# Feed-forward stage of a two-attention network as one block: gating between shared-expert steps, rows gathered by one-hot slot tables

### What does this kernel compute?

```python
gates = sigmoid(xf @ Wg)                       # 4096 x 8
vals, idx = top_k(gates, 2); vals = vals / vals.sum(axis=-1, keepdims=True)
w = zeros((T, E)).at[arange(T)[:, None], idx].add(vals)
shared = silu(xf @ Ws1) * (xf @ Ws3) @ Ws2     # 256 -> 512 -> 256, every token
h = silu(einsum('td,edf->tef', xf, We1)) * einsum('td,edf->tef', xf, We3)
routed = einsum('tef,efd,te->td', h, We2, w)   # 8 experts, two per token
out = (shared + routed) / 3
```

### What was edited?

The two blocks become one. Tokens are taken in pairs of tiles (256), so there are 64 shared steps of 256 tokens by 128 hidden columns, and the down product of a step is issued two steps later. The statistics, normalisation, transposes and gate logits of pair q+1 to q+4 are issued between the first 16 steps, with the gate weights as weights and 256 token columns moving. Prefix sums come from three products with triangular and "earlier" matrices. A table "token of slot" is built from 64 products of one-hot rows (GpSimd) with one-hot tiles (VectorE). The normalised rows are stored once, in token order, and GpSimd gathers each slot tile with an indirect DMA four tiles ahead. The weights of experts 1 and 2 are loaded during the shared steps, over pairs already used. There are 71 slot tiles instead of 72, and attention A writes 2 x 128 blank rows instead of 2 x 9216.

```diff
@@ attention A
-                for rows_d in slot_rows:
-                    sp.dma_start(rows_d[bass.ts(i, 2 * P), :].rearrange("(a p) n -> p a n", p=P),
-                                 blank[:].unsqueeze(1).broadcast_to([P, 2, ROW])).then_inc(blanks_filled, 16)
@@ constants
-SLOT_TILES = TOP * TILES + E
-GT = 4
+SLOT_TILES = TOP * TILES + E - 1
+GT = 2
@@ sync
-                for r in range(4):
-                    sp.wait_ge(scattered[r], 16 * TOP * (TILES // 4))
-                for r in range(3):
-                    sp.dma_start(x_t[:, r, :], rows_d[r * P:(r + 1) * P, :]).then_inc(x_loaded[r], 16)
-                sp.wait_ge(b_ps, STEPS)
-                for e in range(1, SLOTS):
-                    load_expert(sp, e)
+                if t == 18:
+                    store_rows()
+                    signal_expert(0)
@@ gpsimd
-                        pool.indirect_dma_start(out=rows_d[:, :],
-                                                out_offset=bass.IndirectOffsetOnAxis(ap=slots[:, k, t:t + 1], axis=0),
-                                                in_=xn_all[:, t, :], in_offset=None).then_inc(scattered[t % 4], 16)
+            for j in range(HOTS):
+                hot_rows(j)
+            def get_rows(s, r):
+                number = ids[:, s:s + 1] if isinstance(s, int) else ids[:, bass.ds(s, 1)]
+                wait_apart(pool, x_ps, s - 3)
+                wait_apart(pool, w_chosen, s - 3)
+                if not isinstance(s, int) or s >= 4:
+                    wait_apart(pool, x_loaded[r], 4 * (s - r))
+                nc.gpsimd.tensor_copy(idx_get[:, r, :], number).then_inc(idx_get_ready, 1)
+                wait_apart(pool, idx_get_ready, s + 1)
+                pool.indirect_dma_start(out=x_t[:, r, :], out_offset=None, in_=rows_d[:, :],
+                                        in_offset=bass.IndirectOffsetOnAxis(ap=idx_get[:, r, :], axis=0))\
+                    .then_inc(x_loaded[r], 16)
+            with pool.Fori(1, QUADS - 2) as m:
+                for r in range(4):
+                    get_rows(4 * m + r + 4, r)
+                    add_y(4 * m + r, r)
@@ scalar
+            for q in range(STEPS):
+                silu_shared(q)
+                if q < PAIRS:
+                    copy_logits(q)
+                if q + 3 < PAIRS:
+                    normalise(q + 3)
+                if q + 2 < PAIRS:
+                    high(q + 2)
+                high_of_hid(q)
...
+                if q == 6 * KF + 2:
+                    act.wait_ge(b_ps, 6 * KF)
+                    load_expert(act, 1)
...
+            act.wait_ge(b_ps, STEPS)
+            load_expert(act, 3)
-                    load_x(r + 3, (r + 3) % 4)
@@ vector
+            for q in range(STEPS):
+                shared_hid(q)
+                if q + 4 < PAIRS:
+                    mean_and_var(q + 4)
+                if q + 2 < PAIRS:
+                    low(q + 2)
...
+                if 30 <= q < 52:
+                    for j in range(3 * (q - 30), min(3 * (q - 29), HOTS)):
+                        hot_tiles(j)
...
+                low_of_hid(q)
+            def hot_tiles(j):
+                k, t = j % TOP, j // TOP
+                wait(dve, placed_ps, j - RH + 1)
+                nc.vector.tensor_scalar(hot_tile[:, j % RH, 0:TABLE], tile_no[:], in_tile[:, k, t:t + 1],
+                                        from_row[:, k, t:t + 1], ALU.is_equal, ALU.mult).then_inc(hot_tile_ready, 1)
+                nc.vector.tensor_scalar(hot_tile[:, j % RH, TABLE:2 * TABLE], tile_no[:], in_tile[:, k, t:t + 1],
+                                        float(TILES - t), ALU.is_equal, ALU.mult).then_inc(hot_tile_ready, 1)
@@ tensor
+            for q in range(STEPS):
+                if q + 2 < PAIRS:
+                    transpose_tokens(q + 2)
+                shared_step(q)
+                if q < PAIRS:
+                    turn_logits(q)
+                if q + 1 < PAIRS:
+                    gate_logits(q + 1)
...
+                if 31 <= q < 53:
+                    for j in range(3 * (q - 31), min(3 * (q - 30), HOTS)):
+                        place_tokens(j)
+            def shared_step(q):
+                wait(pe, gate_ready, q)
+                shared_up(q, SHARED_GATE, 0, a_ps)
+                wait(pe, hid_ready, q)
+                shared_up(q, SHARED_UP, FF, b_ps)
+                if q >= LAG:
+                    shared_down(q - LAG)
```

More of the change, by code:

```diff
@@ L244, in _ @@
             sp.wait_ge(blank_ready, 1)
-            fill_tiles = slot_rows[0].shape[0] // P
-            for rows_d in slot_rows:
-                sp.dma_start(rows_d[2 * TILES * P:fill_tiles * P, :].rearrange("(a p) n -> p a n", p=P),
-                             blank[:].unsqueeze(1).broadcast_to([P, fill_tiles - 2 * TILES, ROW]))\
-                    .then_inc(blanks_filled, 16)
+            for rows_d in token_rows:
+                sp.dma_start(rows_d[T:T + P, :], blank[:]).then_inc(blanks_filled, 16)
             store_v(0, 0, 0)
@@ L287, in _ @@
         def _(pool):
[L288 to L291, removed]
+            nc.gpsimd.memset(blank[:], 0.0).then_inc(blank_ready, 1)
             nc.gpsimd.memset(ident[:], 0.0).then_inc(ident_zeroed, 1)
@@ L1395 @@
 KF = FF // P
-SLOT_TILES = TOP * TILES + E
-QUADS = SLOT_TILES // 4
-GT = 4
[L1399 to L1403, removed]
+SLOT_TILES = TOP * TILES + E - 1
+TABLE = SLOT_TILES + 1
+QUADS = TABLE // 4
+GT = 2
+PAIRS = TILES // GT
+STEPS = PAIRS * KF
+PAIR = GT * P
+LAG = 2
+HOTS = TOP * TILES
+WEIGHT, FIRST_SLOT = D, D + TOP
+ROW = D + TOP + 1
 SLOTS = 4
@@ new lines, in build_ffn @@
+        logits_T = sb("logits_T", [E, 2, PAIR])
+        gates = sb("gates", [P, TILES, E])
+        below = sb("below", [P, P])
+        ones = sb("ones", [P, P])
+        rank8 = sb("rank8", [P, E])
+        rank8_i = sb("rank8_i", [P, E], I32)
+        slot_no = sb("slot_no", [P, TABLE])
+        slot_no_i = sb("slot_no_i", [P, TABLE], I32)
+        tile_no = sb("tile_no", [P, TABLE])
+        tile_no_i = sb("tile_no_i", [P, TABLE], I32)
+        row_no = sb("row_no", [P, P])
+        row_no_i = sb("row_no_i", [P, P], I32)
@@ new lines, in build_ffn @@
+        part_no = sb("part_no", [P, 1])
+        part_no_i = sb("part_no_i", [P, 1], I32)
+        pad_no = sb("pad_no", [P, 1])
+        before = sb("before", [P, E, E])
+        top = sb("top", [P, TOP, TILES])
+        pick = sb("pick", [P, TOP, TILES, E])
+        first = sb("first", [P, TILES])
+        hot = sb("hot", [P, TOP, TILES, E])
+        mask = sb("mask", [P, TILES, E])
+        counts = sb("counts", [P, 2, P])
+        places = sb("places", [P, TILES, E])
+        n_tiles = sb("n_tiles", [P, E])
@@ new lines, in build_ffn @@
+        n_int = sb("n_int", [P, E], I32)
+        spread = sb("spread", [P, E, E])
+        starts = sb("starts", [P, E])
+        ends = sb("ends", [P, E])
+        ends_int = sb("ends_int", [1, E], I32)
+        slot_f = sb("slot_f", [P, TOP, TILES])
+        slot_i = sb("slot_i", [P, TOP, TILES], I32)
+        in_tile = sb("in_tile", [P, TOP, TILES])
+        of_row = sb("of_row", [P, TOP, TILES])
+        from_row = sb("from_row", [P, TOP, TILES])
+        ids_f = sb("ids_f", [P, TABLE])
+        ids = sb("ids", [P, TABLE], U32)
@@ new lines, in build_ffn @@
+        tile_ge = sb("tile_ge", [1, TABLE, E - 1])
+        tile_e_f = sb("tile_e_f", [1, TABLE + 6])
+        quad_f = sb("quad_f", [1, QUADS + 1])
+        quad_experts = sb("quad_experts", [1, QUADS + 1], I32)
+        idx_get = sb("idx_get", [P, 4, 1], U32)
+        idx_add = sb("idx_add", [P, 4, 1], U32)
+        w_sel = sb("w_sel", [P, 4, 3])
+        x_r = sb("x_r", [P, 4, D])
+        gate = sb("gate", [P, 2, FF])
+        hid = sb("hid", [P, 2, FF])
+        hid_T_parts = [sb(f"hid_T_{part}", [P, 2, FF], F32R) for part in ("high", "low")]
@@ new lines, in build_ffn @@
+        B = [ctx.enter_context(nc.psum_tensor(tag + f"bank{i}", [P, 512], F32)) for i in range(8)]
+        x_t = late[:, 0:4 * ROW].rearrange("p (r n) -> p r n", r=4)
+        y_t = late[:, 4 * ROW:4 * ROW + 4 * D].rearrange("p (r n) -> p r n", r=4)
+        earlier = late[:, 0:2 * NW].rearrange("p (h n) -> p h n", h=2)
+        apart_i = late[:, 2 * NW:4 * NW].bitcast(I32).rearrange("p (h n) -> p h n", h=2)
+        apart_low = late[:, 4 * NW:6 * NW].bitcast(I32).rearrange("p (h n) -> p h n", h=2)
@@ new lines, in build_ffn, with s_raw @@
+        hot_row = late_r[:, 0:RH * P].rearrange("p (r n) -> p r n", r=RH)
+        hot_tile = late_r[:, RH * P:RH * (P + 2 * TABLE)].rearrange("p (r n) -> p r n", r=RH)
+        x_T_parts = [late_r[:, part * 2 * D:(part + 1) * 2 * D].rearrange("p (r k t) -> p r k t", r=2, k=KD)
+                     for part in range(2)]
+        def s_raw(f):
+            return late[:, f % 2 * 3 * D:(f % 2 + 1) * 3 * D]
+        SHARED_GATE, SHARED_UP = B[0], B[1]
+        XT = B[2:4]
+        GATING = B[4]
+        LOGITS_T = GATING[0:E, D:2 * D]
@@ new lines, in build_ffn @@
```

(265 more changed lines are left out.)

1218 lines of the change are left out of this document (501 added, 717 removed).

### What did one profiled run look like?

One profiled execution on the slowest core, in us unless ns is written; L12 is line 12 of the kernel. 1 busy time (PEld: TensorE's weight loads), 2 busy tenths in 40 slices (PEclk: granted clock), 3 DMA queues, 4 the chain that ended last, 5 costly groups with the idle time before them and its releaser, 6 DMA issues. The chain is left out here.

```text
span 2557.1 us, 61307 instructions
## 1 busy us (share of the span) xinstructions
PE 2296.3 (90%) x16896; PEld 1782.6 (70%) x16897; DVE 1599.6 (63%) x3935; ACT 1344.3 (53%) x2931; POOL 1128.2 (44%) x1249
## 2 busy tenths in 40 slices
PE   5888888877996999995799999998997998799998
PEld 2444444437885888883577777777775887688887
DVE  4888888864543444454688887887885453344444
ACT  3888888864221222231677777777775422222222
POOL 4777666664172333335233333332333336233333
PEclk8999999995998999997899999999998699899999
DMA  4777777764146454334211111111112235554432
GB/s 121 193 196 197 197 193 192 193 182 148 55 164 221 103 147 103 56 54 125 84 41 45 45 45 36 43 43 46 42 39 85 90 109 178 164 149 101 103 54 43
DMA packets 225583, 282.76 MB, mean 111 GB/s; under 512 B 25506, under 2 KB 188834, under 8 KB 219170
## 3 DMA queue, kind: packets, MB, share of 16 engines
q1 hardware_dynamic: 178658, 226.24, 29.9%
q0 software_dynamic: 26880, 35.93, 8.2%
q10 hardware_dynamic: 19872, 18.38, 2.8%
HBM read 135.74 MB, written 110.39 MB: 96 GB/s over the span
## 5 line engine op out<-in xcount | busy, mean ns | idle before, releaser
L1130 DVE CUSTOM_DVE_ANT_0 ab_e_t<-ab_s,ab_toep 128x512 f32<-128x512 f32 x512 | 347.2, 689 | 133.6 <-PE ab_s L1284 132.7
L399 ACT ACTIVATE aa_e_t<-aa_s,aa_neg_max 128x512 f32<-128x512 f32 x512 | 351.2, 706 | 83.6 <-DVE aa_neg_max L471 80.8
L1863 ACT ACTIVATE f_gate<-f_bank 128x512 f32<-128x512 f32 x208 | 124.4, 598 | 490.6 <-PE f_bank L2218 354.7
L1040 ACT ACTIVATE ab_e_t<-ab_e_t,ab_neg_max 128x512 f32<-128x512 f32 x512 | 363.4, 721 | 26.0 <-DVE ab_neg_max L1130 26.0
L471 DVE TENSOR_REDUCE aa_neg_max<-aa_s 128x1 f32<-128x512 f32 x512 | 335.2, 685 | 61.8 <-PE aa_s L574 58.0
L1292 PE MATMUL ab_et<-ab_ident_r,ab_e_t 128*128 128x128 f32 x2048 | 318.9, 278 | 22.4 <-DVE ab_e_T L1140 19.1
L2218 PE MATMUL f_bank<-f_ring,f_x_T_high 128*128 x1152 | 332.7, 411 | 2.4 <-ACT f_x_T_high L1873 2.1
L574 PE MATMUL aa_s<-aa_qk_T,aa_k_T 128*128 128x512 f32 x512 | 249.9, 521 | 59.6 <-DMA aa_k_T<-aa_qk_T 45.4
L966 POOL TENSOR_SCALAR ab_parts<-ab_qk 128x512 fp32r<-128x512 f32 x68 | 100.5, 1496 | 449.8 <-DVE ab_qk L1108 449.7
L1292 PEld LDWEIGHTS ab_et<-ab_ident_r,ab_e_t 128*128 128x128 f32 x2048 | 231.1, 141 | 92.5 <-ACT ab_e_t L1040 41.8
L2112 DVE TENSOR_TENSOR f_hid_T_low<-f_bank,f_hid_T_high 128x512 fp32r<-128x512 f32 x144 | 99.6, 692 | 299.5 <-ACT f_hid_T_high L1879 299.5
(11 more groups left out here) (225 smaller groups left out, 4802.2 us busy)
## 6 DMA issues: line engine op xcount, KB each, us to landing
f_ring<-experts_up SPq DMA_DIRECT2D x16, 2048.0 KB, 8.7
f_x_t<-slot_rows ACTq DMA_DIRECT2D x138, 130.0 KB, 2.2
aa_k_T<-aa_qk_T SPq DMA_DIRECT2D x33, 512.0 KB
ab_q_apart<-ab_q_T SPq DMA_DIRECT2D x66, 256.0 KB, 3.8
slot_rows<-aa_blank SPq DMA_DIRECT2D x64, 260.0 KB, 3.4
experts_up<-aa_w_split SPq DMA_DIRECT2D x32, 512.0 KB, 3.7
f_ring<-experts_down SPq DMA_DIRECT2D x16, 1024.0 KB, 11.3
aa_w_raw<-in_L_ffn_We SPq DMA_DIRECT2D x33, 256.0 KB, 4.3
```

Source lines behind the costliest of these rows:

```text
L399: nc.scalar.activation(e_t[:, g, e, :], S[e][:], ACT.Exp, bias=shift, scale=-1.0, accum_out=den[:, g, e:e + 1]).then_inc(exp_done, 1)
L1040: nc.scalar.activation(e_t[:, q, :], e_t[:, q, :], ACT.Exp, bias=neg_max[:, q:q + 1], scale=-1.0)\
L1130: nc.vector.tensor_tensor_reduce(out=e_t[:, s % 8, :], in0=S[(k * 16 + s) % 3][:], in1=toep[:, s, at:at + SEQ], scale=1.0, scalar=3.0e38, ...
```

### How long did it take before?

| what | before |
|---|---|
| time, median of 3 runs | 2557.48 us |
| profiled execution | 2558.86 us, its span 2557.1 us |
| PE busy | 2296.3 us (90%) |
| DVE, ACT, POOL busy | 1599.6, 1344.3, 1128.2 us (63, 53, 44%) |
| TensorE clock granted, mean | 0.946 |
| moved by DMA | 282.76 MB |
| first feed-forward layer, first load to the last gate product | 578.63 to 643.5 us |
| its shared steps, to the first product after them | to 786.35 us |
| its slot tiles | from there to about 1150 us |

### Did it help?

New time over old: 1.0111, so slower.

The new kernel takes 2587.53 us (median of 4 runs, 2586.35 to 2589.2), the one before 2559.39 us (4 runs, 2557.43 to 2561.43): a ratio of 1.0111, 95% interval 1.0099 to 1.0124. It is about 28 us slower, where 75 us faster was forecast.

What follows compares the result with a forecast made beforehand. Gating stage, TensorE-bound shared steps and the stall before the slot tiles set each layer's time; savings of 17, 12 and 5 us made 34 a layer, 68 for both, plus 7 in attention A: 2482 us, range 2425 to 2545.

Steps and rivals of the forecast that it cites:

- the count of the shared steps: New block, each layer: 16 steps at 3.6 us, 48 at 2.4 us; 191 us instead of 208, 17 saved.
- the clock: Start of the new block in each layer: 8 us counted before the clock rises.
- The gating stage as a cost: Before the shared steps in each layer: 65 us with TensorE at a granted clock of 0.50.
- The stall behind the three experts' weights: Before the first slot tile: shrinks by about 12 us a layer, one expert loaded there instead of three.
- the slot tile less: Slot tiles of each layer: one tile fewer, 5 us saved.
- The gather beside each add: Slot tiles: the gather fits into GpSimd's wait, 3 us a tile, so nothing counted; tiles stay at 5.0 us.
- The way to the other side: Slot tiles: gather fills GpSimd's slack, 5.7 us a tile, 99 us lost, about 2580 us; slower given 0.09.
- Fewer blank rows: Attention A: 18 MB fewer blank rows to write, about 7 us saved.

### Why was the prediction wrong?

The main cause of the slower kernel: in the new block the shared expert's down product needs two result banks for each pair of tiles, three turn, and VectorE reads a bank out (the residual addition) only at the end of its list for the step, behind a chain that starts from the very products which TensorE has just ended. TensorE therefore stands at every new pair, 15 times and 35 us in one layer, and its clock falls behind about half of the stalls. With nothing but the two residual additions moved to the start of the step the kernel took 2490.06 us instead of 2587.53, 97 us less; with a fourth bank in turn for 11 of the 15 stalls, and VectorE's order untouched, it took 2520.18 us. The kernel before had banks just as scarce, four for groups of four tiles, and TensorE didn't stand: there 2.89 us of the next step's products lay between the point where VectorE could read the banks out and the product that needed them. That is read from the two timelines; going back to that order in the new kernel was not tried.

The step of the prediction that failed is the count of the shared steps: 3.6 us for each of the first 16, 2.4 us for each of the other 48, with 8 us at the start for the clock, which made the stretch from the first load to the first slot tile 191 us instead of 208. In layer 1 it measured 239 us, and 193 with the residual additions moved. I summed each engine's work for a step and took the fullest engine, and looked at the banks only within a step (gate and up products, which are indeed never waited for long). I didn't follow the bank of the down product from one pair to the next. The steps themselves had the predicted size: 3.6 us in the first 16, 2.15 us bare and 2.47 us with one-hot work (VectorE's part of building the slot table) in the others. But every fourth cost 2 to 5 us more, and the 64 shared steps took 222.0 and 226.9 us in the two layers. With the residuals moved they took 177.9 and 178.3 us, and the kernel came within 8 us of the 2482 predicted. So the place of two additions in VectorE's list decided the sign of the result.

The second part of the same step was the clock, taken as a cost at the start only. After a stall of 2.51 us the next twelve products took 2.62 us instead of 1.64, with the one-hot work in the step; after one of 1.90 us, late in the stage, they took 1.60 and had lost nothing. Over the shared steps of one layer the granted clock was 0.93, and 0.99 with the residuals moved, worth 12 of the 43 us that the move won in that layer. The Trainium skill, page "TensorE: Matmul & The Clock Gate", section "A second HAM failure mode: psum-queue depth-cycling", tells of a kernel whose matrix engine idles a little between groups of products while it cycles through result banks, so that its clock swings between the two levels. This case's traces agree: the mean is 0.93 with the stalls and 0.99 without.

What was right:

- The gating stage as a cost: 65 us at a clock of 0.50, which the new block was to save. In the new block there are 13.6 us from the first load to the first shared step, where 70.4 had been, and the work itself goes between the first 16 steps, at the predicted 3.6 us each where no pair ends.
- The stall behind the three experts' weights and the slot tile less: 17 us a layer predicted, 17.3 and 16.9 us measured. The agreement is in part luck. The stall went whole and not by 12 us: in layer 1 the second and third distance between tiles, 19.57 and 5.92 us before, are 4.86 and 4.78, about 16 us less. About 4 us of that came back in later tiles.
- The gather beside each add costs next to nothing: most tiles take 4.78 to 4.97 us where they had taken 4.88 to 4.97, since GpSimd's wait for the add to land shrank from 121 to 32 us in 200. It isn't quite free, as TensorE waited for gathered rows three times in layer 1, 4.1 us in all. The way to the other side that I named, a gather that fills GpSimd's slack so that a tile takes 5.7 us, did not happen; the kernel was slower by another one, which I hadn't seen.
- Fewer blank rows: 7 us predicted for attention A, 4.3 us measured. The DMA's rate in its slices fell from about 195 to 163 GB/s, so that rate had hardly been what attention A waited for.

### What carries over to other kernels?

When a loop's body is made smaller, list for every buffer that turns how many are needed at a body's start, how many there are, where in its reader's list the freeing operation stands, and what work the waiting engine still has between: a sum of work by engine shows none of this. An operation that frees a buffer belongs at the head of the reader's list, ahead of work that nobody waits for yet. A stall that returns with a fixed period in the distances between like instructions points to a buffer that comes round, and adding one buffer is as good a test of it as moving the reader.

### What did the runs show of the hardware that I had not expected?

A stall can cost more than its length: of 43 us won by removing the stalls of one layer, 12 were products that no longer ran at the lower clock. It need not: behind one stall of 1.90 us the next products took their full-clock time, 1.60 us.

GpSimd makes two index copies for a slot tile, of 128 numbers each. The row of the one behind the add is 0.77 us long, the row of the one behind the gather 0.20 us; before, the one copy, behind the add, had 0.80 us. But the longer row starts before the add's row has ended, and ends 0.20 us behind it (add 949.80 to 951.40 us, copy 950.83 to 951.60). So the copy itself may well take 0.20 us in both places; this was not tested.

Left open: the down result of a tile has 256 columns, half of what a bank of this kernel holds, so two tiles could share one. It was not tried. The Trainium skill, page "PSUM — Partial Sum Buffer", section "The four PSUM rules", says that two accumulation groups open at once in the same bank and partitions can't both start with the clearing flag, since the second clears the first one's marks; no run here shows it. Also open is the tail, 5 us longer after the last slot tile's activation: the first of the three adds behind it starts 3.5 us later than it instead of 0.2.
